# PE lays down every unit's high parts in PSUM, VectorE adds the raw tables; half 0's one-hot rows are spread between the units

### Which function is being tuned?

```python
e = jnp.stack([tbl_0[ids[:, 0]], ..., tbl_31[ids[:, 31]]], axis=1)     # (2048, 32, 16)
row, col = _pair_indices(32)                                            # 496 pairs
z = jnp.sum(e[:, row, :] * e[:, col, :], axis=2)
h = jnp.concatenate([z, dense_ctx], axis=1)                             # (2048, 512)
h = jnp.maximum(h @ W_top1 + b_top1, 0.0)
h = jnp.maximum(h @ W_top2 + b_top2, 0.0)
y = h @ W_top3
```

### What does the change do?

- The units no longer have a TensorE variant (`PE_UNITS` is empty). For every unit TensorE multiplies the upper halves of the raw float32 words, read as bf16, by minus the identity into PSUM (`lift`), and VectorE adds the raw table to that in place (`rest`). The high part that ACT copies is no longer waited for by this, and ACT makes it after the middle part.
- Eight matmuls on zeros follow the lifts of units 0 and 1, behind the fourth copy of the block numbers.
- VectorE makes half 0's one-hots in smaller portions: four blocks of the last kind before the first unit, two more with each of the next three pairs of units, then kind 0 and kind 1.
- The lows come two after two adds. TensorE's look-ups of tile 0 are interleaved with the lifts of units 7 to 9.
- The identity is loaded by ACT's DMA queue, and the weights also wait for two high parts.

```diff
--- before.py
+++ after.py
@@ -9,9 +9,9 @@
 SLOTS = 3
 SUM_SLOTS = 2
 
-WARM_END = 14
-
-PE_UNITS = (2, 4, 6)
+WARM_START, WARM_END = 8, 14
+
+PE_UNITS = ()
 
 FIRST_FIELDS = 27
 ROUND = float(3 * 2 ** 22)
@@ -187,6 +187,7 @@
         ident_loaded = sem("ident_loaded")
         minus_made = sem("minus_made")
         left_made = sem("left_made")
+        lifted = sem("lifted")
         zeros_made = sem("zeros_made")
         row_of_made = sem("row_of_made")
         numbers_spread = sem("numbers_spread")
@@ -250,11 +251,15 @@
 
             return held.bitcast(BF16)[:, :, 1::2]
 
+        def lifts(u):
+
+            return sum(v not in PE_UNITS for v in range(u + 1))
+
         def rest_of(u):
 
             if u in PE_UNITS:
                 return left_made, PE_UNITS.index(u) + 1
-            return rest_made, sum(v not in PE_UNITS for v in range(u + 1))
+            return rest_made, lifts(u)
 
         def part_of(u, part):
             return unit_of(parts[units[u][1]][:, part, :], u)
@@ -291,7 +296,6 @@
             sp.dma_start(rows_in, ids_by_half).then_inc(rows_in_loaded, 16)
             sp.dma_start(const[:, :], consts).then_inc(const_loaded, 16)
             sp.dma_start(ids_all[:, :, :], ids.rearrange("(t p) f -> p t f", p=P)).then_inc(ids_loaded, 16)
-            sp.dma_start(ident[:, :], identity).then_inc(ident_loaded, 16)
             for i, (n, lot) in enumerate(tables):
                 k = kinds[n]
                 for p in (slice(0, k.rows // 16 * 16), slice(k.rows // 16 * 16, k.rows)):
@@ -305,6 +309,7 @@
             for tile in range(SUM_SLOTS):
                 load_dense(sp, tile)
             sp.wait_ge(low_made, KINDS - 1)
+            sp.wait_ge(high_made, KINDS - 1)
             for tensor, source in ((b1_sb[:, :], b1), (b2_sb[:, :], b2), (w3_sb[:, :], w3),
                                    (w1_sb[:, :, :], w1.rearrange("(c p) n -> p c n", p=P)),
                                    (w2_sb[:, :, :], w2.rearrange("(c p) n -> p c n", p=P))):
@@ -446,6 +451,7 @@
                 nc.scalar.copy(wide[:, 0, fields[0] * HALF:(fields[-1] + 1) * HALF].rearrange(
                     "p (b n) -> p b n", b=source.shape[1]), source).then_inc(wide_copied, 1)
 
+            act.dma_start(ident[:, :], identity).then_inc(ident_loaded, 16)
 
             act.wait_ge(zeros_made, 1)
             nc.scalar.copy(hot[0][:, 0, 0, 0:1], zeros[:, 0:1]).then_inc(table_in, 1)
@@ -454,11 +460,8 @@
             for i in range(3):
                 copy_numbers(i)
             for u in range(len(units)):
-                if u - 1 not in PE_UNITS:
-                    high(u)
-                if u in PE_UNITS:
-                    high(u + 1)
                 middle(u)
+                high(u)
                 if u < 2:
                     copy_numbers(3 + u)
                 if u == 2:
@@ -549,42 +552,41 @@
                                         ALU.add, ALU.subtract).then_inc(numbers_made, 1)
 
             def rest(u):
-                dve.wait_ge(tables_loaded[units[u][0]], 32)
-                if u >= 2:
-
-                    dve.wait_ge(low_made, u - 1)
-                held = unit_of(raw[units[u][1]], u)
-                nc.vector.tensor_tensor(split_ps(u), held, upper(held), ALU.subtract).then_inc(rest_made, 1)
+
+                dve.wait_ge(lifted, lifts(u))
+                nc.vector.tensor_tensor(split_ps(u), split_ps(u), unit_of(raw[units[u][1]], u),
+                                        ALU.add).then_inc(rest_made, 1)
 
             def low(u):
                 dve.wait_ge(middle_made, u + 1)
                 nc.vector.tensor_tensor(part_of(u, 2), split_ps(u), part_of(u, 1), ALU.subtract).then_inc(low_made, 1)
 
             def split_tables():
-                for u in range(len(units)):
-                    if u not in PE_UNITS:
-                        rest(u)
-                    if u:
-                        low(u - 1)
-                    if u == KINDS + 1:
-                        first_one_hots(0, [LAST])
-                    if u == KINDS + 3:
-                        first_one_hots(0, range(LAST))
-                low(len(units) - 1)
-
-            def first_one_hots(half, some):
-                if half:
-                    dve.wait_ge(wide_loaded[half], 16)
-                else:
-                    dve.wait_ge(wide_copied, 1 if some == [LAST] else len(SPREADS))
-
-                    dve.wait_ge(table_in, 1)
-                for n in some:
-                    k = kinds[n]
-                    for a in range(k.outer):
-                        nc.vector.tensor_scalar(hot_of(n, half, a), wide_of(n, half),
-                                                const[0:k.rows, k.number + a:k.number + a + 1], 0.0,
-                                                ALU.add, ALU.is_equal).then_inc(hot_made[n], 1)
+
+                dve.wait_ge(wide_copied, 1)
+
+                dve.wait_ge(table_in, 1)
+                first_one_hots(0, LAST, 0, 4)
+                for u in range(0, len(units), 2):
+                    for v in (u, u + 1):
+                        if v not in PE_UNITS:
+                            rest(v)
+                    if u in (0, 2, 4):
+                        first_one_hots(0, LAST, 4 + u, 6 + u)
+                    if u == 6:
+                        dve.wait_ge(wide_copied, len(SPREADS))
+                        first_one_hots(0, 0, 0, kinds[0].outer)
+                    if u == 8:
+                        first_one_hots(0, 1, 0, kinds[1].outer)
+                    low(u)
+                    low(u + 1)
+
+            def first_one_hots(half, n, first, end):
+                k = kinds[n]
+                for a in range(first, end):
+                    nc.vector.tensor_scalar(hot_of(n, half, a), wide_of(n, half),
+                                            const[0:k.rows, k.number + a:k.number + a + 1], 0.0,
+                                            ALU.add, ALU.is_equal).then_inc(hot_made[n], 1)
 
             def select(tile):
                 s = tile % SLOTS
@@ -623,7 +625,8 @@
                         take(n)
                     for n in range(LAST):
                         add(n)
-                    first_one_hots(1, range(1))
+                    dve.wait_ge(wide_loaded[1], 16)
+                    first_one_hots(1, 0, 0, kinds[0].outer)
                     take(LAST)
                     add(LAST)
 
@@ -719,7 +722,7 @@
             dve.wait_ge(masks_made, KINDS)
             split_tables()
             select(0)
-            first_one_hots(1, range(1, LAST))
+            first_one_hots(1, 1, 0, kinds[1].outer)
             for tile in range(LAST_TILE):
                 pairs(tile)
             last_pairs()
@@ -738,6 +741,7 @@
                         last_unit = max(u for u, (_, m, c, _) in enumerate(units)
                                         if m == n and c < (f + 1) * k.outer * width)
                         pe.wait_ge(low_made, last_unit + 1)
+                        pe.wait_ge(high_made, last_unit + 1)
                     for a in range(k.outer):
                         c = (f * k.outer + a) * width
                         for part in range(3):
@@ -769,29 +773,44 @@
                 for _ in range(times):
                     nc.tensor.matmul(out_ps, zeros[:, 0:P], zeros[:, :], start=True, stop=True)
 
-            def left(u):
+            def lift(u):
 
                 pe.wait_ge(tables_loaded[units[u][0]], 32)
-                pe.wait_ge(high_made, u + 1)
-
-                pe.wait_ge(low_made, u - 1)
-                n = units[u][1]
-                rows = kinds[n].rows
+                if u >= 2:
+
+                    pe.wait_ge(low_made, u - 1)
+                held = unit_of(raw[units[u][1]], u)
+                rows, own = kinds[units[u][1]].rows, u in PE_UNITS
                 for b in range(2):
-                    nc.tensor.matmul(split_ps(u)[:, b, :], ident[0:rows, 0:rows], unit_of(raw[n], u)[:, b, :],
-                                     start=True, stop=False)
-                    last = nc.tensor.matmul(split_ps(u)[:, b, :], minus[0:rows, 0:rows], part_of(u, 0)[:, b, :],
-                                            start=False, stop=True)
-                last.then_inc(left_made, 1)
-
-            def first_look_up():
-
-                for i in range(3, len(SPREADS)):
+                    if own:
+                        nc.tensor.matmul(split_ps(u)[:, b, :], ident[0:rows, 0:rows], held[:, b, :],
+                                         start=True, stop=False)
+                    last = nc.tensor.matmul(split_ps(u)[:, b, :], minus[0:rows, 0:rows], upper(held)[:, b, :],
+                                            start=not own, stop=True)
+                last.then_inc(left_made if own else lifted, 1)
+
+            def split_and_look_up():
+
+                pe.wait_ge(ident_loaded, 16)
+                pe.wait_ge(minus_made, 1)
+                pe.wait_ge(zeros_made, 1)
+                for u in range(7):
```

(19 more changed lines are left out.)

### What did one profiled run look like?

How to read it: one execution, slowest core, us unless ns; L and a number is a source line. 1 busy time by engine, 2 the same in 40 slices (tenths; PEclk the granted TensorE clock), 3 DMA queues, 4 the chain that set the end, 5 groups by cost and what they waited for, 6 DMA issues and landing times.

```text
span 376.1 us, 8434 instructions
## 1 busy us (share of the span) xinstructions
PE 305.2 (81%) x3583; PEld 280.9 (75%) x3583; DVE 353.0 (94%) x202; ACT 270.1 (72%) x294; POOL 260.0 (69%) x276
## 2 busy tenths in 40 slices
PE   3258982994699959995998879995999599989795
PEld 1116981994699949994998779885989498977684
DVE  4578899999999999999999999999999999999993
ACT  4545598999969989798979896998789701113221
POOL 5787777777777777777777777777777777775000
PEclk9999997699599978999899969996999889999799
DMA  7968011311310022011310031100010110013000
GB/s 184 255 166 277 12 9 9 112 10 8 112 9 9 7 70 53 7 10 8 112 9 11 7 113 9 10 9 7 9 9 8 8 10 7 9 14 113 0 3 1
DMA packets 17903, 16.96 MB, mean 45 GB/s; under 512 B 9964, under 2 KB 15196, under 8 KB 17866
## 3 DMA queue, kind: packets, MB, share of 16 engines
q1 hardware_dynamic: 8883, 14.11, 12.4%
q0 software_dynamic: 8704, 2.25, 7.6%
q10 hardware_dynamic: 279, 0.07, 0.1%
HBM read 16.34 MB, written 0.07 MB: 44 GB/s over the span
## 4 chain that ended last, share of the span: by engine, by line
DVE 48%; issue 35%; PE 9%; ACT 3%; DMA 2%; SPq 1%; DVEq 0%; ACTq 0%
DVE z L645 33%; DVE emb L612 6%; PE late_ps L744 5%; DVE picked L601 3%; DMA prod<-tables 2%; DVE prod L685 2%; PE emb_ps L781 2%; DVE prod L640 2%; ACT hot L357 1%; DVE hot L585 1%; DVE prod L696 1%; ACT hot L349 1%; SPq L298 1%; PE rows_ps L744 1%; PE mlp_ps L871 0%
## 5 line engine op out<-in xcount | busy, mean ns | idle before, releaser
L338 POOL DMA_INDIRECT emb<-table,ids_all x255 | 242.3, 950 | 77.7 <-issue 77.7
L744 PE MATMUL late_ps<-parts,hot 125*128 125x160 bf16 x1920 | 141.1, 237 | 7.6 <-ACT hot L357 7.6
L744 PEld LDWEIGHTS late_ps<-parts,hot 125*128 125x128 bf16 x1920 | 138.4, 100 | 8.3 <-ACT hot L357 7.7
L645 DVE TENSOR_REDUCE z<-prod 128x496 f32<-128x7936 f32 (+4 forms) x20 | 134.9, 6757 | 0.1
L637 DVE TENSOR_TENSOR prod<-emb_ps,emb 128x7680 f32<-128x7680 f32 x15 | 122.4, 8158 | 1.6
L349 ACT ACTIVATE hot<-wide,const 125x1024 bf16<-125x1024 f16 (+2 forms) x94 | 111.5, 1223 | 0.0
L357 ACT ACTIVATE hot<-hot,const 125x2048 bf16<-125x2048 bf16 (+2 forms) x59 | 103.8, 1780 | 0.1
L744 PE MATMUL rows_ps<-parts,hot 125*128 125x64 bf16 (+1 forms) x1056 | 46.4, 216 | 24.5 <-DVE picked L601 24.5
L744 PEld LDWEIGHTS rows_ps<-parts,hot 125*128 125x128 bf16 x1056 | 44.8, 111 | 27.1 <-issue 27.1
L848 PE MATMUL mlp_ps<-zT,w_sb 128*128 128x256 f32 (+1 forms) x256 | 56.3, 383 | 1.4 <-ACT zT L401 1.4
L848 PEld LDWEIGHTS mlp_ps<-zT,w_sb 128*128 128x128 f32 x256 | 48.3, 205 | 7.4 <-ACT zT L401 2.0
(11 more groups left out here) (68 smaller groups left out, 164.7 us busy)
## 6 DMA issues: line engine op xcount, KB each, us to landing
wide<-numbers_dram SPq DMA_DIRECT2D x7, 960.0 KB, 4.8
emb<-table,ids_all POOLq DMA_INDIRECT x255, 2.4
prod<-tables SPq DMA_DIRECT2D x4, 700.0 KB
w_sb<-w SPq DMA_DIRECT2D x1, 1024.0 KB
parts<-w_last SPq DMA_DIRECT2D x1, 1024.0 KB, 5.4
w_sb<-w SPq DMA_DIRECT2D x1, 512.0 KB
w_sb<-tables SPq DMA_DIRECT2D x1, 350.0 KB
h<-tables SPq DMA_DIRECT2D x1, 336.0 KB
```

The source lines that it names most:

```text
L338: nc.gpsimd.indirect_dma_start(emb[:, s, f * D:(f + 1) * D], None, gathered_tables[f - LOOKED], bass.IndirectOffsetOnAxis(ap=at, axis=0)). ...
L645: nc.vector.reduce_sum(z[:, tile % SUM_SLOTS, first:end], prod_flat[:, first * D:end * D].rearrange("p (q d) -> p q d", d=D), AX_X).then_i ...
L744: last = nc.tensor.matmul(rows_of(n, f), hot[n][0:k.rows, half % 2, a, f * HALF + i * P:f * HALF + (i + 1) * P], parts[n][0:k.rows, part, ...
```

### How long did it take before?

| | before |
|---|---|
| median of 3 runs | 377.53 us (376.8 to 377.63) |
| profiled execution, its own time | 377.94 us |
| its span in the trace | 376.1 us |
| granted TensorE clock | 0.922 |
| DVE busy | 353.0 us (94%) |
| PE busy | 305.2 us (81%) |
| ACT busy | 270.1 us (72%) |
| POOL busy | 260.0 us (69%) |
| DVE in the chain that ended last | 48% |

### What did the forecast say?

VectorE, 94% busy, was taken to set the pace. Terms of -8.9 - 0.8 + 2.8 + 8.5 = +1.6 us were taken as +0.8: 378.3 us, 8 times in 10 between 376.2 and 380.0.

### Did it help?

New time over old: 1.006, so slower.

The changed kernel takes 379.12 us (median of 20 runs, 377.96 to 381.06), the kernel before 376.89 us in the 20 runs beside it (375.32 to 378.25). The ratio is 1.006, 95% interval 1.0046 to 1.0073: slower by 2.2 us.

The account below looks back on a forecast made before the run.

Parts of the forecast that it names:

- the start alone decides: VectorE hardly stops after its first pair product at 47.05 us, so the end moves by what that start moves.
- What goes: In the old splitting, 8.9 us of VectorE waits go, and the masks start about 0.8 us earlier.
- The new waits: VectorE idles about 5 us for unit 1's lift, 2.5 to 3.5 for unit 7's; 8.5 with small waits.
- The adds: All ten units need a VectorE add where TensorE did three: 3 x 0.95 us = 2.8 us more.
- the rival: Theory B of the experiments: the three more VectorE adds are the loss; without them -2.8 us, to 376.3; no chance given.
- The discount: The sum of +1.6 us was taken as +0.8, as look-ups done earlier may overlap better.
- The strongest way to the other side: Warming speeds TensorE: first 30 look-up matmuls take 2.1 us, both new waits lose about 1 us each; 376.5 us.

Follow-up runs that it names:

- the four variants: Changed kernel with: unit 1's lift first, 16 warming matmuls after (376.79 us); no warming (374.63); unit 7's lift before look-ups (377.99); units 2, 4, 6 on TensorE (384.46).

### Why was the prediction right, and where it was off?

**The main cause.** The changed kernel takes 379.12 us, against 376.89 before, because the adds on VectorE now wait for TensorE's lifts, and two lifts stand behind work that they don't need. The new waits took up all that the removed ones had freed: until its first pair product, which moved from 47.05 to 48.18 us, VectorE was idle for 9.43 us after and 9.44 before, started 0.81 us earlier and worked 1.95 us more. The larger wait is that for unit 1's lift, 5.13 us, behind ACT's fourth number copy and eight warming matmuls on zeros. With that lift first and the warming left out, and nothing else changed, the kernel took 374.63 us, faster than the 376.53 us of the kernel before beside it, by a ratio of 0.9932 (0.9911 to 0.9952). The rest of the change, with all three more adds in it, is thus a gain of 1.9 us, and the placing of that lift with the warming costs 4.1 to 4.6 us. The finer portions of one-hots, ACT's new order and the moved loads were not undone one by one. VectorE's timeline shows no wait for any of them between its masks and the first pair product, but ACT's order has a share in the larger wait: the high part of unit 0 now stands ahead of the fourth number copy, which starts at 12.85 us instead of 11.21.

**That the start alone decides.** The prediction said that the end moves by what the first pair product moves, since VectorE hardly stops after it. (That the chain goes "mostly" through VectorE says a little much: it has 48% of the chain that ended last.) Right to within about 1 us: against the changed kernel that product started 1.95, 4.61 and 0.96 us earlier and 4.90 us later in the four variants, and the medians moved by -2.3, -4.5, -1.1 and +5.3 us (-2.0, -4.1, -0.8 and +5.7 if each is set against the kernel before beside it). The change itself moved the product by 1.13 and 1.67 us in two pairs of traces and the medians by 2.23. What the start leaves open is a stall of up to 0.8 us in tile 2, the 0.35 us in the eighth tile and the last layers, which took 1.2 us longer in one trace of the kernel before than in the other.

**What goes.** The 8.9 us of waits in the old splitting were all gone, and the masks started 0.81 us earlier, at 5.53 instead of 6.34 us, where 0.8 was forecast.

**The new waits.** Forecast were about 5 us for unit 1's lift, 2.5 to 3.5 us for unit 7's, and 8.5 us with the small ones; the trace has 5.13, 3.67 and 0.18 us, 9.0 in all, and a second trace 5.13, 3.17 and twice 0.18 us. So the second wait lay at the upper end of its range or just over it. The step that did this was to follow the order on each engine and to price TensorE at the pace that the trace has in sparse stretches (256 columns in 0.21 us) and not at its steady one.

**The adds.** Three more adds were priced at 2.8 us; VectorE's busy time in the stretch grew by 1.95 us, and by 2.25 in the second pair of traces. The adds themselves cost what was said: their lines were busy for 9.72 us after and 6.91 before. What the sum left out is that the rest of the stretch became cheaper. The ten low parts took 9.43 us instead of 9.85, and neighbouring instructions overlapped by 0.5 us more in all (counted line by line, busy time grew by 2.47 us). That the adds alone explain the loss was the rival, and it falls: the kernel of 374.63 us has all of them. Nor does giving them back help in this order: with units 2, 4 and 6 on TensorE again, so that VectorE has three adds less, the kernel took 384.46 us, since the waits for lifts grew from 8.8 to 17.2 us.

**The discount.** The terms summed to +1.6 us, and half of that was then taken off, because earlier look-ups might overlap better. That was the weak step, since no row carried it, and the rows of the changed kernel show no such overlap beyond the last look-up's wait, which was already in the sum. Measured were +2.2 us by the medians and +1.1 and +1.7 us at the first product in two pairs of traces. The undiscounted sum lies in the middle of these. With the terms as measured in the first pair the sum is -8.9 - 0.8 + 1.95 + 9.0 = +1.2 us. The forecast of 378.3 us came out 0.8 us low, and it was helped by its base, 377.53 us, which is 0.6 us above the median of 20 runs; from that median it would have been 377.7 us, 1.4 us low. The order and size of the waits were foreseen; that the time came so close is in part luck, as a base that was too high and a discount that no row carried worked against each other.

**The strongest way to the other side** was that the warming brings TensorE to its fast pace before the first look-up. It did so for a moment only, and not in every execution. In the first trace the lifts of units 2 and 3 took 0.54 us, but the one of unit 4, after 2.95 us of idle time, took 0.90 again; in the second trace, of another execution of the same kernel, those of units 2 and 3 took 0.90 us already, behind the same warming. In the first trace the first 30 look-up matmuls ran at 133 ns each, with a granted clock of 0.50, the lower of the two levels (1.2 GHz). In the kernel before, 3.46 us of TensorE work without a gap, the float32 matmuls of unit 6, stood right ahead of them, and they took 3.01 and 2.24 us in two traces. The change took that work out, and the look-ups started slower, 4.20 and 4.01 us in the two traces. That the one caused the other is borne out by one run: where units 2, 4 and 6 were given back to TensorE in the new order, the same 30 matmuls took 2.47 us. The windows of the changed kernel's first trace, first the sparse lifts, then the first look-up (the third figure from the right is the granted clock):

```profile
23.70:29.30 5.60, 2.49 (x7) 1.01 (x8) 5.51 (x7) 3.80 (x5) 4.38 (x5) 0.50 0.81 267
29.30:33.29 3.99, 3.99 (x31) 3.99 (x30) 1.06 (x2) 1.58 (x2) 3.08 (x4) 0.50 0.90 292
```

The Trainium skill, in "TensorE: Matmul & The Clock Gate", section "Wait — 56ns, not 53.3ns?", has the start-to-start time of back-to-back matmuls as the columns over 1.2 GHz while the array is cold, and over 2.4 GHz plus about 2.5 ns once it is warm; worked out for 160 columns, that is an estimate of 133 and 69 ns. This case agrees, with 3.99 us / 30 = 133 ns here and, in the kernel before, (44.13 - 37.90) us / 90 = 69 ns.

### What carries over to other kernels?

When a step moves to an engine that works in strict order, ask for every instance what stands ahead of it in that engine's queue. A one-engine gain (no float32 matmuls, no waits for ACT) can be lost to one lift queued behind a wait that it doesn't need, and work that only keeps an engine warm has a price where it stands ahead of work that the bounding engine waits for (2.2 us here, with no gain seen). Before a wait is called removable, look at what the releasing engine does until then: a wait for an idle or warming engine goes when the order changes (5.13 us of wait gave 4.1 to 4.6 us here), one for an engine at its own necessary work mostly moves on (3.67 us gave 0.8 to 1.1). And before a short forecast is called good, set it against the base that was measured beside the result: 0.6 us of the base hid as much of the miss here.

### What did the runs show of the hardware?

- Warming was short-lived and not dependable. Behind sixteen matmuls on zeros (3.5 us) the next two lifts took 0.54 us in one trace of the changed kernel and 0.90 in the other, and 0.87 where all sixteen stood in one row (3.60 us). The lifts of units 4 to 6 took 0.90 us in both traces of the changed kernel, and without any warming the first look-up was no slower (3.75 us against 4.20 and 4.01).
- The granted clock of a stretch need not match TensorE's pace. In the kernel without warming the stretch from 25.25 to 28.80 us shows a granted clock of 1.00, while its 30 matmuls took 119 ns each (3.55 us / 30) against 71 ns in a full look-up. In the second trace of the changed kernel the lifts from 23.90 to 29.49 us took 0.90 us each at a granted clock of 1.00, in the first trace at one of 0.50. The pace, time over columns, was the better reading.
- The end is exposed to the same pace. In the second trace of the kernel before, TensorE was idle for 0.79 and 1.49 us just ahead of the last first layer, and groups of four of its matmuls took 1.06 us instead of 0.61. The 14 warming matmuls there took 2.85 us instead of 1.69, and VectorE stood idle for 2.94 us instead of 1.72 before the layer's bias and ReLU (the profile names no releaser for either). In the run without warming the second layer took 2.93 us instead of 2.00, and the time from the last full pair product to the end was 46.3 us instead of 44.7. TensorE's timeline in the second trace of the kernel before, and the window around it with a granted clock of 0.52:

```profile
361.20 0.45 PE L801 MATMUL emb_ps<-ident,z 128*128 128x128 f32 x1 [1.49 <-DVE z L645]
361.44 1.08 PE L830 MATMUL rows_ps<-zT,parts 128*128 128x128 f32 x4
362.31 1.06 PE L830 MATMUL late_ps<-zT,parts 128*128 128x128 f32 x4
...
364.87 2.85 PE L770 MATMUL mlp_ps<-zeros 128*128 128x256 bf16 x14
```

```profile
361.40:367.50 6.10, 6.10 (x31) 5.33 (x31) 6.10 (x5) 0.33 (x2) 0.00 (x0) 0.52 0.00 0
```
